# Reordering one group's turn in the second mixture's sending loop

## The edit

ScalarE's copy of the rows to send moves from the end of a group's turn to its beginning. VectorE's choice of experts for the next group (13 small steps, now the helper `choose`) moves from the beginning of the next group's turn to behind this group's places, and ahead of the addition of this group's biases; the first group's choice runs once ahead of the loop. TensorE transposes the next group's rows ahead of this group's expert weights instead of behind them, and ScalarE copies them out in the same order. The choice behind the last group takes the logits that the program before emptied after the loop.

```diff
 # TensorE
             def logits(b, g):
-                pe.wait_ge(tr.done.sem, tr.done.at(b, 2 * g + 1))
+                pe.wait_ge(tr.done.sem, tr.done.at(b, 2 * g if g else 1))
...
                     ranks(pe, bk, both, before, every).then_inc(small.full.sem, 1)
+                    turn(b, g + 1)
                     pe.wait_ge(ew_ready.sem, ew_ready.at(b, g + 1))
                     bk = tr.fill(pe, b)
                     for i in range(GT):
                         mm = pe.transpose(bk[0:E, i * P:(i + 1) * P], ew[:, i, :], c["ident"][:, :])
                     mm.then_inc(tr.full.sem, 1)
-                    turn(b, g + 1)
                     logits(b, g + 1)
+                    pe.wait_ge(tr.done.sem, tr.done.at(b, 2 * g + 3))
                     bk = add.fill(pe, b)
 # ScalarE
-                    act.wait_ge(diff_ready.sem, diff_ready.at(b, g + 1))
-                    nc.scalar.activation(sm[:, 3, :], sm[:, 2, :], ACT.Exp).then_inc(exp_ready.sem, 1)
-                    bk = tr.empty(act, b)
-                    act.wait_ge(add.full.sem, add.full.at(b, g))
-                    nc.scalar.activation(ewT[:, :], bk[0:E, :], ACT.Copy).then_inc(tr.done.sem, 1)
-                    turned(b)
                     lone_wait(act, landed[g].sem, landed[g].at(b, 0), act_passed)
                     act.wait_ge(h_ready.sem, h_ready.at(b, GT * (g + 1)))
                     for ch in range(2):
                         ins = nc.scalar.activation(sent[:, g, ch, :, 0:P], h[:, g, :, :], ACT.Copy)
                     ins.then_inc(sent_ready.sem, 1)
+                    act.wait_ge(diff_ready.sem, diff_ready.at(b, g + 1))
+                    nc.scalar.activation(sm[:, 3, :], sm[:, 2, :], ACT.Exp).then_inc(exp_ready.sem, 1)
+                    turned(b)
+                    bk = tr.empty(act, b)
+                    act.wait_ge(add.full.sem, add.full.at(b, g))
+                    nc.scalar.activation(ewT[:, :], bk[0:E, :], ACT.Copy).then_inc(tr.done.sem, 1)
 # VectorE
+            def choose(b, link):
+
+                bk = small.empty(dve, b)
+                n = small.emptied
+                dve.tensor_tensor(lg[:, 0, :, :], bk[:, 0:GT * E].rearrange("p (k e) -> p k e", e=E),
+                                  gb[:, :].unsqueeze(1).to_broadcast([P, GT, E]), ALU.add).then_inc(small.done.sem, 1)
+                dve.wait_ge(small.done.sem, small.done.at(b, n))
+                for i in range(2):
+                    if i:
+                        link(dve.scalar_tensor_tensor(lg[:, 1, :, :], hot[:, 0, :, :], -BIG, lg[:, 0, :, :],
+                                                      ALU.mult, ALU.add))
+                    link(dve.tensor_reduce(sm[:, i, :], lg[:, i, :, :], AX, ALU.max))
+                    link(dve.tensor_tensor(eq[:, :, :], lg[:, i, :, :], wide(sm[:, i, :]), ALU.is_ge))
+                    link(dve.tensor_tensor(eq[:, :, :], eq[:, :, :],
+                                           desc[:, :].unsqueeze(1).to_broadcast([P, GT, E]), ALU.mult))
+                    link(dve.tensor_reduce(sm[:, 2, :], eq[:, :, :], AX, ALU.max))
+                    link(dve.tensor_tensor(hot[:, i, :, :], eq[:, :, :], wide(sm[:, 2, :]), ALU.is_equal))
+                dve.tensor_tensor(both[:, 0:GT, :], hot[:, 0, :, :], hot[:, 1, :, :], ALU.add
+                                  ).then_inc(both_ready.sem, 1)
+                dve.tensor_tensor(sm[:, 2, :], sm[:, 1, :], sm[:, 0, :], ALU.subtract).then_inc(diff_ready.sem, 1)
...
             norm(lambda i: slice(i, i + 1), 0)
+            choose(0, first_link)
...
                 for g in range(G):
...
                     dve.wait_ge(sent_ready.sem, sent_ready.at(b, g))
                     norm(lambda i: bass.ds((b * G + g + 1) * GT + i, 1), 1 - g)
...
                     dve.tensor_copy(pos[:, g, :, :], place_of[:, :, :]).then_inc(pos_ready.sem, 1)
+                    choose(b, chain)
                     bk = add.empty(dve, b)
                     x = x_all[:, bass.ds((b * G + g) * GT + 1, GT), :]
                     dve.tensor_tensor(x, x, bk[:, :].rearrange("p (k d) -> p k d", k=GT), ALU.add
                                       ).then_inc(add.done.sem, 1)
-            bk = small.empty(dve, groups // G - 1)
-            dve.tensor_copy(lg[:, 0, :, :], bk[:, 0:GT * E].rearrange("p (k e) -> p k e", e=E)).then_inc(small.done.sem, 1)
```

More of the change, by code:

```diff
@@ L2439, in send_to_two @@
         cleared = ctx.enter_context(nc.semaphore("cleared5"))
+        chosen = ctx.enter_context(nc.semaphore("chosen5"))
         block = ctx.enter_context(nc.Block())
@@ L2543, in norm, with first_link @@
                                       ALU.subtract, ALU.mult).then_inc(h_ready.sem, 1)
+            def choose(b, link):
[17 more added lines that the diff above has]
+                dve.tensor_tensor(sm[:, 2, :], sm[:, 1, :], sm[:, 0, :], ALU.subtract).then_inc(diff_ready.sem, 1)
+            def first_link(ins):
+                count[0] += 1
+                ins.then_inc(chosen, 1)
+                dve.wait_ge(chosen, count[0])
             norm(lambda i: slice(i, i + 1), 0)
+            choose(0, first_link)
+            count[0] = 0
             with dve.Fori(0, groups // G) as b:
@@ L2550, in chain @@
                     dve.wait_ge(route.sem, route.at(b, count[0]))
[L2552 to L2558, removed]
-                for g in range(G):
[L2561 to L2571, removed]
+                for g in range(G):
                     dve.wait_ge(sent_ready.sem, sent_ready.at(b, g))
@@ L2589, in _ @@
                     dve.tensor_reduce(place_of[:, :, :], places[:, :, :, :], AX, ALU.add).then_inc(small.done.sem, 1)
-                    dve.wait_ge(small.done.sem, small.done.at(b, 2 * g + 2))
+                    dve.wait_ge(small.done.sem, small.done.at(b, n))
                     dve.tensor_copy(pos[:, g, :, :], place_of[:, :, :]).then_inc(pos_ready.sem, 1)
+                    choose(b, chain)
                     bk = add.empty(dve, b)
```

## What the kernel has to compute

```python
h = _layernorm(x, ln2_g, ln2_b).reshape(B * S, D)
logits = h @ gate_w + gate_b                    # 8 experts
topv, topi = jax.lax.top_k(logits, TOPK)        # TOPK = 2
gw = jax.nn.softmax(topv, axis=-1)
ew = jnp.sum(jax.nn.one_hot(topi, E, dtype=h.dtype) * gw[..., None], axis=1)
hid = jax.nn.relu(jnp.einsum('td,edf->etf', h, W1) + b1[:, None, :])
out_e = jnp.einsum('etf,efd->etd', hid, W2) + b2[:, None, :]
moe = jnp.einsum('etd,te->td', out_e, ew)
return x + moe.reshape(B, S, D)
```

## Where the time went without the edit

| what | value |
|---|---|
| time, median of 3 executions | 5913.27 us (5898.34 to 5915.76) |
| span of the profiled execution, first to last instruction | 5889.4 us |
| sending loop, first to last indirect DMA issue | about 5357 to 5556 us of the span |
| in 5357 to 5556 us (199 us): GpSimd busy | 127.12 us |
| TensorE busy, weight loads busy | 121.48 us, 106.42 us |
| VectorE busy | 93.83 us |
| ScalarE busy | 39.06 us |
| granted TensorE clock there | 0.50 |
| DMA share, rate there | 0.13, 43 GB/s |
| after it: table of tiles 5556 to 5571 us, experts and taking back 5571 to 5889 us | 15 us, 318 us |

### Profiler output for the unedited kernel

How to read it: one execution, slowest core, us unless ns; L and a number is a source line. 1 busy time by engine, 2 the same in 40 slices (tenths; PEclk the granted TensorE clock), 3 DMA queues, 4 the chain that set the end, 5 groups by cost and what they waited for, 6 DMA issues and landing times. The chain is left out here.

```text
span 5889.4 us, 206293 instructions
## 1 busy us (share of the span) xinstructions
PE 5116.8 (87%) x78381; PEld 3850.7 (65%) x78382; DVE 3572.9 (61%) x6984; ACT 2858.6 (49%) x5746; POOL 2687.1 (46%) x3045
## 2 busy tenths in 40 slices
PE   4899999999999999999999876689997999995596
PEld 3666666666676666666666644556665666664596
DVE  6666666666666666666666655544445666664444
ACT  1555555555555555555555412433332545551275
POOL 5766666666666666666666533410002000005553
PEclk9999999999999999999999978899998999995598
DMA  4000000000000000000000012200000000001124
GB/s 114 21 25 26 25 25 24 23 25 26 25 25 25 25 26 25 25 26 25 25 26 25 18 40 55 84 1 0 0 0 3 1 0 0 0 0 55 42 70 131
DMA packets 126316, 167.38 MB, mean 28 GB/s; under 512 B 33016, under 2 KB 110880, under 8 KB 123052
## 3 DMA queue, kind: packets, MB, share of 16 engines
q1 hardware_dynamic: 94924, 123.07, 6.9%
q0 software_dynamic: 14080, 26.64, 1.3%
q10 hardware_dynamic: 16640, 8.39, 0.7%
HBM read 118.84 MB, written 105.69 MB: 38 GB/s over the span
## 5 line engine op out<-in xcount | busy, mean ns | idle before, releaser
L942 PE MATMUL bank<-wc,shifted 128*128 128x512 f32 (+1 forms) x2344 | 1070.5, 577 | 11.4 <-issue 8.1
L942 PEld LDWEIGHTS bank<-wc,shifted 128*128 128x128 f32 x2344 | 409.8, 197 | 297.7 <-issue 284.9
L1332 ACT ACTIVATE TT<-bank 128x512 bf16<-128x512 f32 x640 | 367.6, 594 | 361.3 <-PE bank L1068 248.0
L1419 POOL TENSOR_TENSOR qa<-qa,qt 128x512 f32<-128x512 f32 x390 | 487.6, 1272 | 34.8 <-POOL qt L1414 34.8
L1097 PE MATMUL bank<-X,kqe 64*64 64x64 f32 x12480 | 447.3, 221 | 41.6 <-DVE rb L1604 19.5
L1414 POOL TENSOR_TENSOR qt<-qp,cq 128x256 f32<-128x256 f32 x780 | 459.2, 620 | 23.2 <-POOL qa L1419 23.2
L1097 PEld LDWEIGHTS bank<-X,kqe 64*64 64x64 f32 x12480 | 399.6, 135 | 88.0 <-issue 78.2
L1650 DVE TENSOR_TENSOR yb<-bank,masks 128x512 bf16<-128x512 f32 x512 | 351.9, 687 | 162.8 <-PE bank L1049 162.8
L1332 ACT ACTIVATE T<-bank 128x512 bf16<-128x512 f32 x512 | 287.1, 595 | 252.3 <-PE bank L1061 250.3
L3295 DVE TENSOR_REDUCE mxp_full<-bank_full 128x2 f32<-128x512 f32 x524 | 325.6, 685 | 111.4 <-PE bank_full L3044 111.4
L1806 POOL IOTA ids_l1m<- 128x128 int32 x1 | 0.2, 245 | 761.5 <-ACTq L146 761.5
(11 more groups left out here) (547 smaller groups left out, 12800.1 us busy)
## 6 DMA issues: line engine op xcount, KB each, us to landing
sent_l0f<-blank_l0f SPq DMA_DIRECT2D x64, 528.0 KB
sent_l1m<-blank_l1m SPq DMA_DIRECT2D x64, 528.0 KB
xin<-sent_l1m SPq DMA_DIRECT2D x139, 66.0 KB
taken_l1m<-back_l1m SPq DMA_DIRECT2D x16, 512.0 KB, 8.6
xin<-sent_l0f SPq DMA_DIRECT2D x75, 66.0 KB, 1.8
x_sb<-in_L_attn_x_dram SPq DMA_DIRECT2D x32, 128.0 KB, 2.8
cw_stage<-in_L_attn_conv_w_dram SPq DMA_DIRECT2D x4, 1024.0 KB, 6.3
x_rows<-x_sb ACTq DMA_DIRECT2D x8, 512.0 KB, 11.6
```

The costliest lines, as they stand in the source:

```text
L942: mm = pe.matmul(bk[:, cols], src[:, j, :], w["wc"][:, j, at * 512 + cols.start:at * 512 + cols.stop], start=(j == 0), stop=(j == TAPS - 1 ...
L1332: nc.scalar.activation(dst, bk[:, :].rearrange("p (h a u) -> p h a u", h=8, u=1 << l), ACT.Copy).then_inc(actb.done.sem, 1)
L1419: ins = pool.tensor_tensor(qa[:, H, :], qa[:, H, :], qt[:, H, :], ALU.add)
```

## Expected

GpSimd was to bound the sending loop at about 11.15 us a group; 21 us from fifteen periods plus 2.5 us from the first send take 23.5 us off 5913.3 us: 5889.8 us, expected 5890 us, within 5876 to 5906 us.

## Measured

The edit hardly moved the run time (-0.47%).

Over 12 executions each, the changed kernel has a median of 5870.76 us and the kernel before 5905.49 us. The ratio, with one disturbed execution left out, is 0.9953 (95% interval 0.9937 to 0.997), which is 27.8 us less (18 to 37 us). On the 5913.27 us from which the prediction started, that ratio gives 5885.5 us. The profiled executions span 5889.4 us before and 5858.9 us after, a difference of 30.5 us.

A forecast was written before the change was run, and what follows sets the result against it.

The forecast's parts named there:

- GpSimd takes over at 11.15 us: Sending loop: GpSimd sets the new pace, 9.89 + 0.20 + 0.91 us plus 0.1 to 0.2 us, about 11.15 us a group.
- The ring ends below GpSimd: Sending loop: choice, ranks, transposes, logits, choice lose the 2.79 us gap before the choice, from 12.55 to 9.8 us.
- a little more: Sending loop: moving the expert weights' transposes behind the next group's shortens the ring further, with no figure given.
- The first send 2.5 us sooner: First group of the sending loop: its send no longer waits behind the row copy, so comes about 2.5 us sooner.
- a condition of GpSimd's new pace: Sending loop: GpSimd sets the pace, about 11.15 us, with the row copy early and the places ready well before.
- The choice that is now done once more behind the last group: End of the sending loop: this choice runs while GpSimd still issues; no time was added for it.
- 21 us from 15 periods: Sending loop: 1.4 us a group comes out, which over fifteen periods gives 21 us.
- The strongest way to a slower end: GpSimd's issues stretch to 1.6 us from 1.27 us: 13.7 us a group, kernel about 5930 us; slower by over 0.3%: 0.04.

## Review

### Why the prediction was right

**The main cause.** A ring of choice, ranks, transposes, logits and the next choice set the old pace, 12.58 us a group: with half of GpSimd's issues left out, the kernel before kept exactly that pace. The change took two things out of this ring. One is the addition of a group's biases, which stood ahead of the next group's choice and held it back until the bias matmuls were done, 2.79 us from the logits' end to the choice's first step. The other is the expert weights' transposes, which stood ahead of the next group's. The ring by itself then needs 9.08 us, as the changed kernel with half its issues showed, and GpSimd, with eight issues and their setup, sets the pace at 11.14 us. The stage went from 229.2 to 204.9 us.

**What each part is worth.** With only the addition put back ahead of the choice, the ring held the pace again, at 11.74 us. So the addition is 2.66 us of the ring (11.74 - 9.08) and the rest of the new order 0.84 us (12.58 - 11.74), which the rows put on the transposes. In the stage, putting the addition back cost 9.0 of the 24.3 us; of the 15.3 us that were kept, 2.6 us are the earlier first send and 12.6 us the 0.84 us in 15 periods. No run took out the addition alone; by these figures the ring would then need 9.9 us (an estimate: 12.58 - 2.66), already below GpSimd's 11.14 us.

**GpSimd takes over at 11.15 us: right.** The prediction summed 9.89 us of issues and gaps, 0.20 us for the copy of numbers and 1.0 to 1.1 us for GpSimd's semaphore steps. Measured were 11.14 us a group, with 1.01 us for the steps. That the steps cost about 1 us even when nothing is awaited could be read from the 0.91 us between the end of ScalarE's copy and the issue it released.

**The ring ends below GpSimd: right, its size was off.** The prediction took only the 2.79 us of the addition out of the ring and said 9.8 us; the changed kernel with half its issues showed 9.08 us. The prediction named the expert weights' transposes as "a little more" and gave them no figure; they are the 0.84 us that the ring stayed shorter by with the addition put back, while the addition itself came to 2.66 us and not 2.79 us. It did not matter to the forecast, since either figure is below 11.1 us, but it is the whole gain a group of the kernel with the addition put back. This is also why 3.5 us taken out of the ring brought 1.44 us: the rest ends up as waiting on VectorE and ScalarE.

**The first send 2.5 us sooner: right.** It came 2.63 us sooner (7.35 against 9.98 us from the first choice's first step). With the row copy put back to the end of ScalarE's turn, the changed kernel kept its pace of 11.13 us and lost 2.4 us of the stage, so that part of the change is worth this one start and no more. The prediction made the early row copy a condition of GpSimd's new pace; it was not one. The choice that is now done once more behind the last group cost nothing, as forecast: from the last issue to the next stage's setup it is 15.60 us before and 15.59 us after.

**The sum.** Forecast were 21 us from 15 periods and 2.5 us from the start, 23.5 us. The stage lost 21.6 and 2.6 us, 24.3 us in all with rounding. The measured ratio of 0.9953 means 27.8 us with an interval of 18 to 37 us, which holds both. The forecast of 5890 us is 23.5 us below the 5913.27 us known then; the same ratio on that number gives 5885.5 us, inside the range of 5876 to 5906 us. The median of 5870.76 us itself lies 19.0 us below the forecast and outside the range: 7.8 us of that because the kernel before ran at 5905.49 us in the same comparison, and 11.2 us because the two medians differ by 34.7 us instead of 23.5 us. What the stage shows of these 11.2 us is 0.8 us; the rest is in whole executions, which differ by more than that. The profiled pair differs by 30.5 us, and the 6 us that are too many arose in the attention stages ahead, where the code is the same.

**The strongest way to a slower end did not come.** The issues, now closer together, were to stretch to 1.6 us. The changed kernel's issues still start 1.27 us apart (5482.45, 5483.72, 5485.00 us), with the DMA rate in the loop up from 43 to 49 GB/s.

**What the wait alone would have said.** The old profile had GpSimd wait 35.0 us for ScalarE's row copy, over 14 groups, and the row copy is the first thing that the change moves. Moved alone, it left the stage at 228.9 us (229.2 before): the pause ahead of the issue stayed at 2.6 us and its releaser became the places. They had been ready 2.51 us ahead of the copy (5479.79 against 5482.30 us), so GpSimd started earlier in the ring's period, once, and then waited as long as before for a ring that turned no faster. The Trainium skill, in Perfetto Trace Analysis, Optimization Strategy, says to find the gaps on the engine one is optimising for, find the semaphore that it waits on and who updates it, and make those dependencies start sooner or complete faster. The trace agrees where that step is repeated: the first releaser by itself was worth 0.3 us, while the places behind it, followed back through their ring to the biases and the transposes, were worth 21.6 of the 24.3 us.

### What to carry to other kernels

When a loop over several engines keeps a steady pace, look for the ring of dependencies that closes on itself, and take out of it what nobody in it needs (here an addition to the residual that stood in program order between the logits and the choice, and transposes that stood ahead of those which the logits wait for). The gain then ends at the next limit, which can be summed from the rows: issues, gaps and the fixed semaphore steps of the busiest engine. Moving what releases an engine last, where a ring sets the pace, shifts the engine's start once and leaves the pace alone, even if the releaser behind it comes clearly earlier (here 2.5 us). To tell which of an engine and a ring holds the pace, one can leave half of the engine's work out and read the loop alone: here, with half of GpSimd's issues gone, the old pace stayed at 12.58 us, and the new one fell from 11.14 to 9.08 us.

### What the runs showed of the hardware

With the row copy alone moved first, the loop became 0.13 us a group slower although nothing was added to it. The small VectorE step L2575 (tensor_scalar, 128x4) took 0.37 us (median) instead of 0.16 us, and was long in 13 of 16 groups. What had changed for it is when it starts against GpSimd's issues. In the kernel before it starts up to 0.52 us behind the start of an issue:

```profile
5476.95 0.97 POOL L2521 DMA_INDIRECT sent_l1m<-sent,pos  x1 [0.30 <-issue]
5477.47 0.16 DVE L2575 TENSOR_SCALAR sm<-sm 128x4 f32<-128x4 f32 x1
```

With the row copy moved it starts about 0.6 us behind one (5477.16 behind 5476.53 us, 5489.89 behind 5489.30 us). The seven traces hold this step (L2586 in the changed kernels) 105 times behind some issue, and they agree. All 31 steps that started 0.55 to 0.84 us behind the start of an issue were long, 0.20 to 0.39 us, and each ended within 0.04 us of that issue's end. Of the 34 that started 0.51 us behind it or less, all but one (0.20 us) took 0.15 to 0.17 us, and so did all 35 that started 0.95 us behind it or more. At 0.52 us there are both, four steps of 0.16 us and one of 0.41 us. The issue that a long step met was often slightly longer too (up to 1.06 us instead of 0.97 us). That the later part of an issue holds the step back until the issue ends is inferred from these coincidences; no run isolated it.

The Trainium skill, in SBUF — State Buffer, Who interferes with whom, states that a tensor_scalar on VectorE can, where its operands allow it, enter a two-port mode in which it and GpSimd contend for a shared pair of ports, and that whoever issues first has the pair for the whole instruction while the other blocks. The rows agree in that the stretched step is a tensor_scalar and ends with GpSimd's issue. They do not show the whole issue blocking it, since a step that started 0.05 us behind an issue's start (5471.68 behind 5471.63 us, with the addition ahead of the choice) took its usual 0.16 us.

The issues of one group start 1.27 us apart in all seven kernels, with four issues in a group as with eight: 0.97 us of issue and 0.30 us between. Only the first pair of the loop is further apart (1.37 to 1.38 us), and behind a stretched issue it is up to 1.36 us. Setting up a group on GpSimd costs a further 1.01 us between its copy of numbers and the first issue when all that it waits for is long there, in 15 of 16 groups of the changed kernel.
